# Attention of the second and third layer: one unrolled row of steps over all heads and batches, one masked reading per head

## The edit

The function is written anew for the two layers, fully unrolled without a hardware loop. There is one row of steps, 8 x 16 heads and 7 steps of tail: step s does the scores and the masked reading of head s and turns head s-2; the values of a group of four follow three steps after its last head, and a batch's reciprocals, spreading, division, output and update stand at steps 0 to 5 of the next batch. The three banks of scores are one tile of 1444 columns, filled by matmuls of 512, 512 and 420 columns, read by one VectorE instruction that also gives the row's extreme; to this end the sign of the queries and of the bias is turned and a minimum taken. The next head's score matmuls wait until that reading has ended. The emptying alternates between two and one jobs a head for VectorE in both layers. The bias and the spreading of the reciprocals move from VectorE to GpSimd. L2 has four stacks instead of two, and the loads of context and masks run one batch ahead instead of two.

```diff
-LAGS = (3, 2, 3, 1)
+LAG, TAIL = 2, 7
...
-    SHIFTED = (2, 6, 10, 14)
...
+    H, G, GW = NH, 4, 4
+    NS = B * H
+    widths, at = [512, 512, S2 - 1024], [0, 512, 1024]
+    SPLITS = [(0, 482), (482, 964), (964, S2)]
+    U, NR, NP = 3, 4, 3
...
+    def shares(s):
+        return "vav" if s % 2 == 0 else "ava"
+
+    def weighted_after(s):
+
+        return sum(shares(x % H).count("a") for x in range(s + 1))
+
+
+    extras = {s: [] for s in range(NS + TAIL)}
+    for n in range(B):
+        if n < B - 1:
+            for k, h in enumerate((1, 3, 4)):
+                extras[n * H + h].append((f"K{k}", n + 1))
+            for k, h in enumerate((7, 8, 9)):
+                extras[n * H + h].append((f"V{k}", n + 1))
+            if kind == 1:
+                for k, h in enumerate((10, 11, 12)):
+                    extras[n * H + h].append((f"G{k}", n + 1))
+        extras[(n + 1) * H + 2].append(("R", n))
+        extras[(n + 1) * H + 5].append(("O", n))
+    OF = {"K": "a", "V": "v", "G": "a", "R": "a", "O": "v"}
+
+    first = [(f"K{k}", 0) for k in range(3)] + [(f"V{k}", 0) for k in range(3)]
+    if kind == 1:
+        first += [(f"G{k}", 0) for k in range(3)]
+    jobs = [(x, OF[x[0][0]]) for x in first]
+    for s in range(NS + TAIL):
+        if 0 <= s - LAG < NS:
+            jobs += [((s - LAG, k), e) for k, e in enumerate(shares(s - LAG))]
+        jobs += [(x, OF[x[0][0]]) for x in extras[s]]
+    ring = Ring(jobs, banks=NR)
...
+                def load_group(n, j):
+                    if n:
+
+                        sp.wait_ge(score_full, (n - 1) * H + 4 * (j + 1))
+                    sp.wait_ge(kp_stored, (n + 1) * 16)
+                    src = W["k_dram"][n % 2].rearrange("a (d j n) s -> j (a d) (n s)", d=8, j=4)[j]
+                    for a in range(3):
+                        sp.dma_start(stack[j][24 * a:24 * a + 24].rearrange("r n s -> r (n s)"),
+                                     src).then_inc(stack_loaded[j], 16)
...
+                for n in range(B):
+                    if n + 1 < B:
+
+                        sp.wait_ge(ring_full, ring.full(0, ("V2", n)))
+                        if kind == 1:
+                            sp.wait_ge(ring_full, ring.full(0, ("G2", n)))
+                        load_ctx(n + 1)
+                        sp.wait_ge(bias_ready, n + 1)
+                        load_mask(n + 1)
+                        sp.wait_ge(score_full, n * H + 1)
+                        load_q(n + 1)
+                        store_parts(n + 1)
+                        for j in range(4):
+                            load_group(n + 1, j)
+                sp.wait_ge(q_loaded, B * 16)
...
+                def build_bias(n):
+
+                    pool.wait_ge(ld_mask, (n + 1) * 16)
+                    if n >= 2:
+                        pool.wait_ge(max_ready, (n - 1) * H)
+                    b = bias[n % 2][:]
+                    if kind == 1:
+                        i_ = nc.gpsimd.tensor_scalar(b, mask[:], -NEG_MASK, NEG_MASK, ALU.mult, ALU.add)
+                    else:
+                        if n == 0:
+                            pool.wait_ge(ld_const, 16)
+                        nc.gpsimd.tensor_scalar(b, pad[:], FLT_MAX, None, ALU.mult).then_inc(pad_scaled, 1)
+                        pool.wait_ge(pad_scaled, n + 1)
+                        i_ = nc.gpsimd.tensor_tensor(b, b, attn[:], ALU.subtract)
+                    i_.then_inc(bias_ready, 1)
+
...
+                build_bias(0)
+                for s in range(NS + TAIL):
+                    n, h = divmod(s, H)
+                    if kind == 1 and 0 <= s - LAG < NS:
+                        weight(s - LAG)
+                    if h == 0 and n:
+                        spread_rden(n - 1)
+                    if n < B - 1:
+                        if 5 <= h < 11:
+                            split_op(pool, nc.gpsimd, n + 1, 2 * (h - 5))
+                            split_op(pool, nc.gpsimd, n + 1, 2 * (h - 5) + 1)
+                        if h == 11:
+                            build_bias(n + 1)
...
-                def scores(step, par, h, u):
-                    m = h * U + u
-                    if m >= SB or not isinstance(step, int):
-                        pe.wait_ge(score_used, step * (H * U) + (m - SB + 1))
...
+                def scores(s):
+                    n, h = divmod(s, H)
+                    if s:
+                        pe.wait_ge(max_ready, s)
+                    if h == 0:
+                        pe.wait_ge(q_loaded, (n + 1) * 16)
+                    if h % 4 == 0:
+                        pe.wait_ge(stack_loaded[h // 4], (n + 1) * 48)
+                    for u in range(U):
+                        i_ = nc.tensor.matmul(s_ps[0:T, at[u]:at[u] + widths[u]], Qs[n % 2][:, h, :],
+                                              stack[h // 4][:, h % 4, at[u]:at[u] + widths[u]], start=True, stop=True)
                     i_.then_inc(score_full, 1)
...
-                with pe.Fori(0, B // 2) as i:
-                    for par in range(2):
-                        n = i * 2 + par
-                        b = pe.snap((n + 1) % B)
...
-                        for s in steps:
-                            if s == H:
-                                operands(ring, n, n + 1)
-                            for u in range(U):
-                                scores(n + s // H, par ^ (s // H), s % H, u)
-                                if u < 3:
-                                    turn(n, par, s - LAG, u)
-                            j = group_at(s)
-                            if j is not None:
-                                if kind == 0 or j == G - 1:
-                                    spread(n, par, j)
-                                values(n, par, j)
-                            if kind != 3:
-                                for name, _ in plan[s]:
-                                    project(ring, n, n + 1, 1 - par, b, name)
-                            if kind == 0 and s in (LAG + 6, LAG + 10):
-                                output(n, (s - LAG - 6) // 4)
+                for s in range(NS + TAIL):
+                    if s < NS:
+                        scores(s)
+                    if 0 <= s - LAG < NS:
+                        for k in range(3):
+                            turn(s - LAG, k)
+                    for name in extras[s]:
+                        extra(name)
+                    n, j = divmod(s - 6, H)
+                    if s >= 6 and j % 4 == 0 and n < B:
+                        values(n, j // 4)
...
-                    for u in range(U):
-                        m = h * U + u
-                        wait_apart(dve, ready, score_full, step * (H * U) + (m + 1))
-                        i_ = v.tensor_tensor_reduce(prob[:, slot, at[u]:at[u] + widths[u]], s_ps[m % SB][0:T, 0:widths[u]],
-                                                    bias[par][:, at[u]:at[u] + widths[u]], 1.0, -FLT_MAX,
-                                                    ALU.add, ALU.max, mpart[:, par, h, u:u + 1])
-                        i_.then_inc(score_used, 1)
-                        between(u)
-                    dve.wait_ge(score_used, step * (H * U) + (h + 1) * U)
-                    v.tensor_reduce(nmax[:, par, h:h + 1], mpart[:, par, h, :], AX.X, ALU.max,
-                                    negate=True).then_inc(max_ready, 1)
...
+                def masked(s):
+                    n, h = divmod(s, H)
+                    if h == 0:
+                        dve.wait_ge(bias_ready, n + 1)
+                    if s >= NP:
+                        dve.wait_ge(ring_full, ring.full(0, (s - NP, 2)))
+                    dve.wait_ge(score_full, s + 1)
+                    v.tensor_tensor_reduce(prob[:, s % NP, :], s_ps[0:T, 0:S2], bias[n % 2][:], 1.0, FLT_MAX,
+                                           ALU.add, ALU.min, nmax[:, n % 2, h:h + 1]).then_inc(max_ready, 1)
...
+                for s in range(NS + TAIL):
+                    n, h = divmod(s, H)
+                    if s < NS:
+                        masked(s)
+                    if 0 <= s - LAG < NS:
+                        turned(s - LAG)
+                    for name in extras[s]:
+                        if name[0][0] == "V":
+                            value(name)
+                    if n:
+                        if h == 0:
+                            reciprocals(n - 1)
+                        if h == 4:
+                            divide(n - 1)
+                        if h == 5:
+                            update(n - 1)
...
-            queries(nc, K, f"q{kind}", wq[:], bq[:, 0:1], float(D if kind == 3 else D // NH) ** -0.5, XT, W["q"],
+            queries(nc, K, f"q{kind}", wq[:], bq[:, 0:1], -float(D // NH) ** -0.5, XT, W["q"],
```

More of the change, by code:

```diff
@@ L476, in attention @@
[L476 to L505, removed]
@@ L526, in attention @@
[L526 to L548, removed]
+        kT = sb("k", [P, S2])
@@ new lines, in attention @@
```

(193 more changed lines are left out.)

602 lines of the change are left out of this document (95 added, 507 removed).

## The computation

```python
# second layer
logits = jnp.einsum('bhqd,bhkd->bhqk', q, k) / jnp.sqrt(dh)
neg = (1.0 - mask) * -1000000000.0           # mask: 8 x 100 x 1444
attn = jax.nn.softmax(logits + neg[:, None], axis=-1)
attn = attn * group_prob[:, None, :, :]      # 8 x 100 x 1444
out = jnp.einsum('bhqk,bhkd->bhqd', attn, v)
return out.transpose(0, 2, 1, 3).reshape(B, -1, 128) @ wo_k + wo_b
# third layer
scores = jnp.einsum('bhtd,bhsd->bhts', q, k) * 8 ** -0.5 + attn_mask
scores = jnp.where(pad, -jnp.inf, scores)
probs = jax.nn.softmax(scores, axis=-1)      # then values and output as above
```

## Baseline

| | before |
|---|---|
| time, median of 3 (range) | 2644.81 us (2635.74 to 2652.96) |
| profiled execution, its span | 2648.1 us, 2646.4 us |
| mean granted TensorE clock | 0.853 |
| PE / DVE / ACT / POOL busy | 76% / 66% / 46% / 32% |
| one 482-column score matmul (L720), median | 368 ns |
| one DVE maximum join (L966), L1's and L2's | 156 ns |
| one DVE emptying with product (L988, L1) | 570 ns |
| one GpSimd product (L673, L1) | 1045 ns |

### Profiler output for the unedited kernel

The page is one execution under the profiler, slowest core; times in us unless marked ns, Lnnn a source line. Parts: engine busy times, 40 slices in busy tenths (PEclk is TensorE's granted clock), DMA queues, the critical chain, the costliest instruction groups (busy, mean ns, idle before and its releaser), DMA issues. The chain is left out here.

```text
span 2646.4 us, 49095 instructions
## 1 busy us (share of the span) xinstructions
PE 2021.2 (76%) x15800; PEld 1472.3 (56%) x15800; DVE 1746.5 (66%) x4431; ACT 1218.4 (46%) x2101; POOL 839.7 (32%) x844
## 2 busy tenths in 40 slices
PE   3799999999998528988889813129898988695758
PEld 2455655565565317877777602117787777352536
DVE  3687777877774327778778676437787878553344
ACT  0465655665563105556555500007776767221312
POOL 0366566666665004445444400001221111000000
PEclk6899999999998757889898855558999999896979
DMA  1100000000000064435353400264344333003510
GB/s 51 46 23 12 12 23 12 14 21 20 4 1 0 17 100 123 103 92 125 91 129 98 104 1 0 59 96 107 95 121 106 102 87 82 0 0 92 139 34 7
DMA packets 85684, 155.41 MB, mean 59 GB/s; under 512 B 25788, under 2 KB 63964, under 8 KB 80288
## 3 DMA queue, kind: packets, MB, share of 16 engines
q1 hardware_dynamic: 85456, 152.43, 23.9%
HBM read 122.43 MB, written 29.97 MB: 58 GB/s over the span
## 5 line engine op out<-in xcount | busy, mean ns | idle before, releaser
L960 DVE CUSTOM_DVE_ANT_0 attn_prob<-attn_score,attn_bias 100x482 f32<-100x482 f32 (+1 forms) x783 | 500.7, 653 | 130.6 <-PE attn_score L720 102.0
L731 PEld LDWEIGHTS attn_ring<-k_ident,attn_prob 100*121 100x121 f32 (+1 forms) x3072 | 467.2, 199 | 80.2 <-issue 31.5
L731 PE MATMUL attn_ring<-k_ident,attn_prob 100*121 100x100 f32 (+1 forms) x3072 | 477.5, 281 | 13.8 <-ACT attn_prob L888 8.2
L888 ACT ACTIVATE attn_prob<-attn_prob,attn_nmax 100x1444 f32<-100x1444 f32 x261 | 391.9, 1502 | 161.1 <-DVE attn_nmax L966 161.0
L1305 POOL TENSOR_TENSOR attn_acc<-attn_acc,attn_z 121x400 f32<-121x400 f32 (+2 forms) x352 | 366.3, 1041 | 71.1 <-ACT attn_z L1464 23.9
L1342 PE MATMUL attn_score<-attn_Q,attn_kT 128*121 128x400 f32 (+2 forms) x832 | 354.9, 510 | 21.1 <-DVE attn_rm L1516 17.7
L720 PE MATMUL attn_score<-attn_stack,attn_Q 72*100 72x482 bf16 (+1 forms) x783 | 315.7, 405 | 67.6 <-issue 27.0
L1457 ACT ACTIVATE attn_z<-attn_score,attn_bias 121x400 f32<-121x400 f32 (+2 forms) x416 | 246.5, 593 | 253.9 <-PE attn_score L1342 250.7
L1353 PE MATMUL attn_av<-attn_z,attn_V 121*128 121x400 f32 (+2 forms) x832 | 356.4, 513 | 0.0
L1520 DVE SCALAR_TENSOR_TENSOR attn_rm<-attn_score,attn_bias,attn_rm 121x400 f32<-121x400 f32 (+2 forms) x384 | 242.6, 632 | 164.4 <-ACT attn_z L1457 159.9
L673 POOL TENSOR_TENSOR attn_pT<-attn_pT,attn_GT 121x400 f32<-121x400 f32 x160 | 166.0, 1045 | 320.1 <-ACT attn_pT L882 319.6
(11 more groups left out here) (450 smaller groups left out, 2726.8 us busy)
## 6 DMA issues: line engine op xcount, KB each, us to landing
attn_stack<-k SPq DMA_DIRECT2D x210, 270.8 KB
k<-attn_kparts SPq DMA_DIRECT2D x18, 1083.0 KB, 4.6
attn_ctxT<-ctxT SPq DMA_DIRECT2D x20, 722.0 KB, 9.8
attn_kT<-ctxT SPq DMA_DIRECT2D x10, 722.0 KB, 10.5
attn_V<-in_ctx SPq DMA_DIRECT2D x10, 665.5 KB
ctxT<-attn_ctxT SPq DMA_DIRECT2D x8, 722.0 KB, 3.2
attn_mask<-in_mask_BxSxS_ik SPq DMA_DIRECT2D x10, 564.1 KB
attn_group<-in_fside_BxSxS SPq DMA_DIRECT2D x10, 564.1 KB
```

The lines of the kernel that those rows point to most:

```text
L731: i_ = nc.tensor.transpose(ps[0:kc, x * T:(x + 1) * T], prob[:, slot, c0:c0 + kc], ident[0:T, 0:T])
L888: nc.scalar.activation(p, p, ACT.Exp, bias=nmax[:, par, h:h + 1], accum_out=den[:, par, h:h + 1]).then_inc(prob_ready, 1)
L960: i_ = v.tensor_tensor_reduce(prob[:, slot, at[u]:at[u] + widths[u]], s_ps[m % SB][0:T, 0:widths[u]], bias[par][:, at[u]:at[u] + widths[u] ...
```

## Measured

The edit cost 1.4% of the run time.

The changed kernel took 2678.39 us (median of 4 runs, 2675.4 to 2688.97), the kernel before beside it 2640.27 us. The ratio is 1.0145, with a 95% interval from 1.0095 to 1.0194: slower by 1.45%, a small loss but clear of the noise, where 2555 us was forecast. The profiled execution has a span of 2674.8 us against 2646.4 us.

The account below looks back on a forecast made before the run. VectorE and TensorE together were taken to bound the attentions within a batch, both standing still at its end. L1 at 55 us a batch and L2 at 53 gave 8 x 9 + 8 x 2 = 88 us less, about 2555 us, range 2475 to 2630.

Parts of the forecast that it names:

- the late load: Context's load in a batch, issued only at its start behind a stack, needed by TensorE at step 1: adds 3 to 5 us.
- The sixteen steps: A batch's 16 head steps in L1 and L2: 2.8 us each, 2.9 to 4.4 with values or projections, about 50 us summed.
- The batch's end: From division to update 3.5 us, after 2.8 us waiting for last values: about 6 us removed in each of 16 batches.
- loop edges: Three times in L1 TensorE stood idle some 8 us more before the first scores, returning at half clock; the change removes this.
- The one reading: Masked reading in both attentions: three readings and a join, 2.1 us a head, become one estimated at 1.65 us.
- the chain: Scores, reading and next scores can't overlap: matmuls with drain about 1 us plus reading 1.65 us, given as 2.8 us a step.
- about 3 us a head: Pace of the two attentions within a batch of the kernel before, bound by VectorE and TensorE together.
- The rival named beforehand: Serial chain and late context idle TensorE every step, long half clock, 3.7 us steps, about 2700 us; slower by over 1%: 0.07.

## Afterwards

### Why the prediction was wrong, and what the experiments put in its place

**The main cause.** The change moved the load of the next batch's context behind the batch's four stack loads. The load is issued only as the batch starts, lands 15.4 to 19.2 us later in L1 and mostly 7.6 to 8.2 us later in L2 (4.4 us where no stack load is queued ahead of it), and TensorE, which takes its work in order, stops for it at head 1 in 14 of the 16 batches (all that load a context for the next batch). With this load alone moved ahead of the stacks, and issued some seven heads earlier, the changed kernel took 2564.7 us instead of 2678.4, 3.3% less than the kernel before (interval 2.6% to 3.9%); 92.3 us of TensorE's waits for the context vanished, and TensorE's busy time in the two attentions fell by 24 us (831 to 807) for the same matmuls, at a mean granted clock of 0.94 instead of 0.86 in L1 and 0.90 instead of 0.87 in L2. Together these are 116 us, about what the kernel gained. So the measured slowdown of 1.45% is a late load, and the rest of the change is a gain.

**The step that failed.** The prediction saw the late load, put one stack in front of it and gave it 3 to 5 us a batch. That term failed. It measured 13 to 15 us a batch in L1 by the gaps between exponentials (26.0 to 27.6 us for the first four against 12.6 in the last batch, which loads nothing), 14 us in the first batch of L2 and 4 to 7 us in the others of L2 (16.7 to 20.0 us against 12.9).

Three things were missing from the term. First, what stands in front: in L1 it is not one stack but four, 12 loads of 270.8 KB each. There the keys' parts are stored late, in one batch at 1106.6 us, 16 us before the next batch's first exponential, against 31 us in a batch of L2; GpSimd, which splits them, also does ScalarE's share of the products in L1. All 12 loads were issued in the 8.5 us before the context's, and by the windows' GB/s the DMA engines had moved about 1.4 of their 3.3 MB when the context was asked for (an estimate). In L2, its first batch apart, three of the four stacks had been asked for 12 us or more before the context, and only the last one stood close ahead of it; there the forecast's picture was right. From the issue of the context's load at 1119.35 us to the projection at 1135.78 us 16.4 us passed. The Trainium skill, page "DMA: Bandwidth & Descriptors", section "Queues, rings and completion order", says that each DMA engine takes the descriptors of a ring in order; the trace agrees, in that the same load landed in 4.4 us with no stack load ahead of it.

Second, what stands behind: TensorE's order of work turned a wait for keys that are needed only 15 heads later into a stop of every engine. Third, the clock: after the wait it was 0.50 to 0.59 for the next steps, which the prediction counted only in its rival; in L2 waits of 1.3 to 2.8 us came to 4 to 7 us in this way.

**The sixteen steps.** A second term was too small, and the size of the loss hides it. Besides the load the sum had about 50 us for the 16 steps of a batch, and the load's 5 us a batch in L1 and 3 in L2 are 64 us in all. So with the load in time the forecast's own sum gives about 2490 us, and that kernel took 2564.7, some 70 us more. Its batches took a mean of 53.7 us in L1 and 55.0 in L2 (425.9 and 436.6 us over 127 steps, times 16). In most batches of L2 it was 54.7 us, of which about 4 are the two steps at half clock; without them it would be 50.7, an estimate. The sum had gone by TensorE at full clock.

**The batch's end.** It was counted as 6 us in each of 16 batches, and 8 us more at three loop edges of L1. This was right in kind: with the early context the three steps over a batch's edge take 2.69, 2.69 and 4.87 us in most batches of both layers, where the kernel before had a gap of 7.8 to 14.0 us in L2 and 9.3 to 19.8 in L1. The loop edges cost L2 some 5 us each as well (12.6 to 14.0 us against 7.8 to 9.4), which the forecast left out. But the edge was idle time in which a late load cost little. Moved behind the stacks in the kernel before, the same load cost 26 to 29 us in all, and nothing in L2: from the second batch on TensorE came to it 15 to 29 us after its issue, and in the changed kernel 5.4 to 9.3 us after it. The change removed the hiding place and made the load late at once.

**The one reading.** It was estimated at 1.65 us and measured 1.66; the chain was estimated at 2.8 us a step and measured 2.69. The "about 3 us a head" of before holds as a mean in both layers (the gap at the batch's end left out, about 3.2 us in the shortest batches of L1 and 2.95 in those of L2), but in L2 many single steps stood at 2.64 us already, under the new chain's 2.69. With three readings in the new row, the turns and the emptying between them, and the early context the kernel took 2536.4 us against 2564.7 with one. VectorE's readings are busy for 482 us instead of 425, so the gain is not VectorE's work. It is TensorE's clock: in L1 it was 0.98 instead of 0.94, in L2 0.95 instead of 0.90, and TensorE was busy for 767 us instead of 807 with the same matmuls. In batches of L1 without half clock one reading was even faster, 51.1 to 51.3 us against 52.6. In L2 a step with values alone took 4.19 us with one reading and 3.5 us with three.

**The rival named beforehand** was the chain together with the late context, TensorE idle in every step, long stretches at half clock and steps of 3.7 us, at about 2700 us. The time came near it, and its late context is the main cause, but the picture of the steps was not: the median gap between exponentials was 3.0 us in L1 and 2.8 in L2, the mean granted clock 0.86 and 0.87, and with the context early and the chain in place the kernel is 114 us faster. What is true of the chain's part is about 4 us a batch in L2: the clock fell to half once a batch, mostly at heads 12 to 14, and the values of a group took 3.91 us instead of 2.27.

**The total.** With the load in time the kernel took 2564.7 us, close to the 2555 forecast, but that is partly luck: the forecast had 64 us for the late load in it, which were gone, and the sixteen steps took some 70 us more than it had for them. What the unrolled row, the batch's end inside the next batch, the other shares of emptying and the bias on GpSimd are worth each was not tried apart; together, with three readings and the early context, they make 2536.4 us, 4.3% less than the kernel before (interval 3.65% to 4.96%).

### What to carry to other kernels

When a reordering closes the idle edge between two batches, write down for each load the moment of its issue, what is queued ahead of it and the first instruction that needs it: here an idle edge of 8 to 20 us hid most of a late load (26 to 29 us of loss with the edge, 114 without it). On an engine that works in order, put work that needs a load only behind a point where the load has surely landed, however unimportant its result is for the next heads. Joining several readings of PSUM into one saves fixed costs, but a consumer that reads all banks at once keeps the producer from refilling any. Here the joined reading was 1.5 us a batch better where TensorE's clock stayed up, and reading bank by bank was 28 us better in all, since TensorE was at half clock less of the time, though idle for 16 us more. Compare such variants by the granted clock of the stage too, and not by busy time alone.

### What the hardware showed that was not expected

At the start of L2 the two instructions that build the bias on GpSimd (3.88 and 3.25 us) ran beside VectorE's splitting of the keys, and VectorE was held up. The timeline of the changed kernel:

```profile
1752.90 3.88 POOL L561 TENSOR_SCALAR attn_bias<-attn_pad 100x1444 f32<-100x1444 uint8 x1 [42.17 <-DMA attn_pad<-in_mask_BxS_bf]
...
1752.98 4.08 DVE L474 CAST attn_kparts<-attn_k 128x482 bf16<-128x482 f32 x1
...
1756.87 3.25 POOL L563 TENSOR_TENSOR attn_bias<-attn_bias,attn_attn 100x1444 f32<-100x1444 f32 x1
1757.09 3.55 DVE L476 TENSOR_TENSOR attn_kparts<-attn_k,attn_kparts 128x482 bf16<-128x482 f32 x1
1760.75 0.41 DVE L474 CAST attn_kparts<-attn_k 128x482 bf16<-128x482 f32 x1
```

A cast of 0.41 us took 4.08 and a subtraction of 0.66 us took 3.55, each as long as the GpSimd instruction beside it: about 6.6 us, once in L2 (the same happened with the early context, 4.05 and 3.55 us). The Trainium skill, page "GPSIMD Engine Reference", section "Specifications", states that GpSimd's SBUF interfaces are shared with VectorE, with contention for VectorE instructions in a two-port mode or with two SBUF inputs. The trace agrees for the subtraction, which has two SBUF inputs; the cast has one, and no trace here shows in which mode it ran. The masked readings, which read PSUM and one SBUF tile, took 1635 to 1665 ns throughout, with the bias built beside them or not.
